# Stage two of a relational graph layer: fp32 products in place of split fp32r products

### What does this kernel compute?

```python
transformed = jnp.einsum('ni,rio->rno', h, weight)
msg = transformed[rel_type, src] * norm
out = jax.ops.segment_sum(msg, dst, num_segments=h.shape[0])
...
x = _layernorm(x + out, axis=-1)
```

### What does the change do?

Stage two runs in plain fp32. ScalarE evacuates a group once, into `a`; there is no lower part of the aggregate or of W; W is loaded straight to its place, with no wait between the 16 loads; each k-tile is one matmul of 256 columns in place of one of 512 and one of 256; and the residual is added in one step in place of two.

```diff
@@ -206,10 +204,8 @@
         z_out = sb("z_out", [P, F])
         flag_f = sb("flag_f", [1, 1])
         flag_i = sb("flag_i", [1, 1], I32)
-        w_raw = sb("w_raw", [P, 2, KH, F])
-        w_parts = sbf("w_parts", [P, R, KH, 2, F], F32R)
-        a_hi = sbf("a_hi", [P, 2, KH, R, SB], F32R)
-        a_lo = sbf("a_lo", [P, 2, KH, R, SB], F32R)
+        w = sbf("w", [P, R, KH, F])
+        a = sbf("a", [P, 2, KH, R, SB])
         fast.close()
 
         w_sb = sb("w_sb", [P, R, KH, F])
...
@@ -358,11 +350,8 @@
                 sp.wait_ge(edges_turned, b)
 
             def load_weights(n):
-                if n >= 2:
-
-                    sp.wait_ge(w_lower_made, n - 1)
-                sp.dma_start(w_raw[:, n % 2, :, :], weight[n, :, :].rearrange("(k p) n -> p k n", p=P)).then_inc(
-                    weights_in[n % 2], 16)
+                sp.dma_start(w[:, n, :, :], weight[n, :, :].rearrange("(k p) n -> p k n", p=P)).then_inc(
+                    weights_in, 16)
 
             edges = (src, dst, rel, norm_i)
             tails = [tail[a, :] for a in range(4)]
...
@@ -572,9 +561,7 @@
 
                 wait(dve, products_made, b, 1, -1)
                 wait(dve, own_rows_in, b, 16, -16)
-                dve.tensor_tensor(z_own[:, :], xr[:, :], ps_z[:, b % 2, 0:F], ALU.add).then_inc(upper_added, 1)
-                wait(dve, upper_added, b, 1, -1)
-                dve.tensor_tensor(z[:, :], z_own[:, :], ps_z[:, b % 2, F:2 * F], ALU.add).then_inc(residual_added, 1)
+                dve.tensor_tensor(z[:, :], xr[:, :], ps_z[:, b % 2, 0:F], ALU.add).then_inc(residual_added, 1)
                 wait(dve, residual_added, b, 1, -1)
                 dve.bn_stats(z_stat[:, :], z[:, :]).then_inc(variance_steps, 1)
                 wait(dve, variance_steps, b, 2, -3)
...
@@ -587,27 +574,10 @@
                 dve.tensor_scalar(z_out[:, :], z[:, :], z_mv[:, 0:1], z_rstd[:, :],
                                   ALU.subtract, ALU.mult).then_inc(rows_normalised, 1)
 
-            def lower_part(b, g):
-
-                for h in range(KH):
-
-                    wait(dve, a_upper_made, b, GROUPS * KH, KH * g + h + 1)
-                    at_g = slice(g * GN, (g + 1) * GN)
-                    dve.tensor_tensor(a_lo[:, b % 2, h, :, at_g],
-                                      ps_a[:, g % OPEN, h, :].rearrange("p (n r) -> p r n", r=R),
-                                      a_hi[:, b % 2, h, :, at_g].bitcast(F32), ALU.subtract).then_inc(
-                                          a_lower_made, 1)
-
             def tile_block(b, sums, products, rows_):
                 for t in range(CT):
                     if sums:
                         slot = ring_slot(b, t)
-                        if not products and t in WEIGHTS_AT:
-                            n = WEIGHTS_AT[t]
-
-                            dve.wait_ge(w_upper_made, n + 1)
-                            dve.tensor_tensor(w_parts[:, n, :, 1, :], w_raw[:, n % 2, :, :],
-                                              w_parts[:, n, :, 0, :].bitcast(F32), ALU.subtract).then_inc(w_lower_made, 1)
                         for ahead in prepared(b, t, KEYS):
                             keys(ahead)
                         for ahead in prepared(b, t, LATE):
...
@@ -620,12 +590,6 @@
                         dve.tensor_scalar(spread[:, slot, 0:(end - first) * R], iota[:, 0:(end - first) * R],
                                           key[:, b % SLOTS, t:t + 1], meta[:, b % SLOTS, 3, t:t + 1],
                                           ALU.is_equal, ALU.mult).then_inc(spreads_made, 1)
-                    for g in range(GROUPS):
-                        due = group_tiles[g][1] + EVAC_LAG + 1
-                        if sums and t == due:
-                            lower_part(b, g)
-                        if products and t == due - CT:
-                            lower_part(b - 1, g)
                     if rows_ and t == NORM_AT:
                         normalise(b)
 
...
@@ -692,19 +656,13 @@
 
                     wait(act, products_made, b, 1, -1)
                 for h in range(KH):
-                    act.activation(a_hi[:, b % 2, h, :, g * GN:(g + 1) * GN],
+                    act.activation(a[:, b % 2, h, :, g * GN:(g + 1) * GN],
                                    ps_a[:, g % OPEN, h, :].rearrange("p (n r) -> p r n", r=R),
-                                   ACT.Copy).then_inc(a_upper_made, 1)
+                                   ACT.Copy).then_inc(a_made, 1)
 
             def tile_block(b, sums, products, rows_):
                 for t in range(CT):
                     if sums:
-                        if not products and t in WEIGHTS_AT:
-                            n = WEIGHTS_AT[t]
-
-                            act.wait_ge(weights_in[n % 2], 16 * (n // 2 + 1))
-                            act.activation(w_parts[:, n, :, 0, :], w_raw[:, n % 2, :, :], ACT.Copy).then_inc(
-                                w_upper_made, 1)
                         for ahead in prepared(b, t, CONVERT):
                             convert_edges(ahead)
                         for ahead in prepared(b, t, COPY):
...
@@ -773,17 +731,14 @@
                 if n == 0:
                     if b == 1:
 
-                        pe.wait_ge(w_lower_made, R)
-
-                    wait(pe, a_lower_made, b, GROUPS * KH, 0)
+                        pe.wait_ge(weights_in, 16 * R)
+
+                    wait(pe, a_made, b, GROUPS * KH, 0)
 
                     wait(pe, residual_added, b, 1, -2)
 
-                zk, ak = ps_z[:, (b + 1) % 2, :], (b + 1) % 2
-                pe.matmul(zk, a_hi[:, ak, h, r, :], w_parts[:, r, h, :, :].rearrange("p a f -> p (a f)"),
-                          start=n == 0, stop=False, skip_group_check=True)
-                ins = pe.matmul(zk[:, 0:F], a_lo[:, ak, h, r, :], w_parts[:, r, h, 0, :],
-                                start=False, stop=n == KH * R - 1, skip_group_check=True)
+                ins = pe.matmul(ps_z[:, (b + 1) % 2, 0:F], a[:, (b + 1) % 2, h, r, :], w[:, r, h, :],
+                                start=n == 0, stop=n == KH * R - 1)
                 if n == KH * R - 1:
                     ins.then_inc(products_made, 1)
 
...
@@ -810,7 +765,7 @@
                             for g in groups:
                                 if group_tiles[g][0] == t:
 
-                                    wait(pe, a_lower_made, b, GROUPS * KH, KH * (g - OPEN) + h + 1)
+                                    wait(pe, a_made, b, GROUPS * KH, KH * (g - OPEN) + h + 1)
                             for g in groups:
                                 begin, stop = max(first, g * GN), min(end, (g + 1) * GN)
                                 ins = pe.matmul(
```

More of the change, by code:

```diff
@@ L115, in build @@
     SEEK_ROW, SEEK_GATHER, SEEK_EDGE, SEEK_TURN, SEEK_TABLE = 2, 5, 10, 11, 13
-    WEIGHTS_AT = {2 * n + 1: n for n in range(R)}
     WEIGHTS_BEFORE = 7
@@ L200, in build @@
         z = sb("z", [P, F])
-        z_own = sb("z_own", [P, F])
         z_stat = sb("z_stat", [P, 6])
@@ L299, in build @@
         tiles_summed = sem("tiles_summed")
-        a_upper_made = sem("a_upper_made")
         products_made = sem("products_made")
@@ L303, in build @@
         residual_added = sem("residual_added")
-        upper_added = sem("upper_added")
         variance_steps = sem("variance_steps")
@@ L320, in build @@
         optional_hits_summed = sem("optional_hits_summed")
-        w_upper_made = sem("w_upper_made")
-        w_lower_made = sem("w_lower_made")
-        a_lower_made = sem("a_lower_made")
+        a_made = sem("a_made")
         rows_in = [sem(f"rows_in{t}") for t in range(CT)]
-        weights_in = [sem(f"weights_in{n}") for n in range(2)]
+        weights_in = sem("weights_in")
         block = ctx.enter_context(nc.Block())
```

### Where does the old version spend its time?

One profiled execution on the slowest core, in us unless ns is written; L12 is line 12 of the kernel. 1 busy time (PEld: TensorE's weight loads), 2 busy tenths in 40 slices (PEclk: granted clock), 3 DMA queues, 4 the chain that ended last, 5 costly groups with the idle time before them and its releaser, 6 DMA issues.

```text
span 2499.9 us, 33116 instructions
## 1 busy us (share of the span) xinstructions
PE 2206.0 (88%) x12267; PEld 1927.5 (77%) x12267; DVE 1151.7 (46%) x2871; ACT 269.9 (11%) x559; POOL 1560.9 (62%) x1675
## 2 busy tenths in 40 slices
PE   5599889899888999989888998998899898989988
PEld 4478778778777878878777887887778787878777
DVE  4344444454444454444544454444445444444443
ACT  2011110111110111110101011101101111111110
POOL 6666666666666666666666666666666666666660
PEclk7799999999999999989999999998999999999999
DMA  4333333333333333333333333333333333333331
GB/s 138 103 97 97 100 93 98 93 99 96 93 92 100 96 94 96 98 92 97 93 101 94 98 94 99 97 97 92 99 96 96 96 99 97 96 97 98 96 93 21
DMA packets 107612, 238.86 MB, mean 96 GB/s; under 512 B 31109, under 2 KB 54705, under 8 KB 107455
## 3 DMA queue, kind: packets, MB, share of 16 engines
q0 software_dynamic: 79056, 215.91, 30.3%
q1 hardware_dynamic: 28398, 20.81, 2.9%
HBM read 230.14 MB, written 6.62 MB: 95 GB/s over the span
## 4 chain that ended last, share of the span: by engine, by line
PE 77%; issue 10%; another core or an unknown queue 6%; DVE 4%; ACT 2%; DMA 0%; SPq 0%; POOL 0%; POOLq 0%
PE ps_a L816 55%; PE ps_z L783 15%; PE ps_z L785 7%; DVE a_lo L596 3%; ACT a_hi L695 1%; DVE spread L620 1%; PE ps_m L767 1%; PE ps_m L753 0%; DMA raw<-in_edge_weight 0%; DMA rows<-in_x,idx 0%; SPq L352 0%; ACT raw_f L675 0%; DVE w_parts L609 0%; DVE key L549 0%
## 5 line engine op out<-in xcount | busy, mean ns | idle before, releaser
L446 POOL DMA_INDIRECT rows<-in_x,idx x1642 | 1553.8, 946 | 875.9 <-issue 442.6
L816 PE MATMUL ps_a<-spread,rows 128*128 128x128 f32 (+15 forms) x8820 | 1788.2, 335 | 204.0 <-issue 180.5
L816 PEld LDWEIGHTS ps_a<-spread,rows 128*128 128x128 f32 x8820 | 1370.1, 198 | 380.1 <-issue 241.1
L783 PE MATMUL ps_z<-w_parts,a_hi 128*128 128x512 f32 x1568 | 865.2, 554 | 48.7 <-DVE a_lo L596 27.9
L596 DVE TENSOR_TENSOR a_lo<-ps_a,a_hi 128x512 fp32r<-128x512 f32 x392 | 252.5, 686 | 1190.8 <-ACT a_hi L695 933.7
L620 DVE TENSOR_SCALAR spread<-ps_i,key,meta 128x272 f32<-128x272 f32 (+13 forms) x1715 | 753.4, 502 | 65.2 <-remote 37.9
L785 PE MATMUL ps_z<-w_parts,a_lo 128*128 128x256 f32 x1568 | 455.4, 290 | 16.6 <-issue 16.2
L695 ACT ACTIVATE a_hi<-ps_a 128x512 fp32r<-128x512 f32 x392 | 212.9, 595 | 1934.5 <-PE ps_a L816 1537.2
L783 PEld LDWEIGHTS ps_z<-w_parts,a_hi 128*128 128x128 f32 x1568 | 314.3, 200 | 90.3 <-DVE a_lo L596 33.0
L785 PEld LDWEIGHTS ps_z<-w_parts,a_lo 128*128 128x128 f32 x1568 | 315.3, 201 | 52.2 <-issue 29.0
L723 ACT ACTIVATE z_std<-z_mv,eps_col 128x1 f32<-128x1 f32 x49 | 14.4, 295 | 234.2 <-issue 147.8
(11 more groups left out here) (53 smaller groups left out, 132.2 us busy)
## 6 DMA issues: line engine op xcount, KB each, us to landing
rows<-in_x,idx POOLq DMA_INDIRECT x1642
xr<-in_x SPq DMA_DIRECT2D x48, 128.0 KB
out<-z_out SPq DMA_DIRECT2D x48, 128.0 KB
w_raw<-in_L_gnn_weight SPq DMA_DIRECT2D x16, 256.0 KB
raw<-in_src SPq DMA_DIRECT2D x48, 17.5 KB
raw<-in_dst SPq DMA_DIRECT2D x48, 17.5 KB
raw<-in_edge_type SPq DMA_DIRECT2D x48, 17.5 KB
raw<-in_edge_weight SPq DMA_DIRECT2D x48, 17.5 KB
```

What stands on the lines that cost most here:

```text
L446: pool.indirect_dma_start(rows[:, rows_slot(b, t), :], None, x, bass.IndirectOffsetOnAxis(ap=index, axis=0)).then_inc(rows_in[t], 16)
L783: pe.matmul(zk, a_hi[:, ak, h, r, :], w_parts[:, r, h, :, :].rearrange("p a f -> p (a f)"), start=n == 0, stop=False, skip_group_check=True)
L816: ins = pe.matmul(ps_a[:, g % OPEN, h, (begin - g * GN) * R:(stop - g * GN) * R], rows[:, rows_slot(b, t), h * P:(h + 1) * P], spread[:, s ...
```

### How long did it take before?

| what | value |
|---|---|
| time, median of 3 runs | 2507.52 us (2494.2 to 2508.94) |
| profiled execution | 2501.59 us, its span 2499.9 us |
| mean granted TensorE clock, share of full speed | 0.938 |
| TensorE matmul busy | 2206.0 us (88%) |
| VectorE / ScalarE / GpSimd busy | 1151.7 / 269.9 / 1560.9 us |
| chain by engine | PE 77%, issue 10%, another core or an unknown queue 6%, DVE 4%, ACT 2% |
| chain by line | stage one L816 55%, stage two L783 15% and L785 7%, a_lo L596 3% |
| stage two products | 1568 k-tiles, two matmuls each |
| a_lo, VectorE L596 | 392 of mean 686 ns, 252.5 us busy |
| a_hi, ScalarE L695 | 392 of mean 595 ns, 212.9 us busy |
| wait of GpSimd's gather for L816 | 318.6 us |

### What was predicted before the run?

TensorE was taken to bound the kernel where the change acts. From 2507 us, +130 for longer products, -45 for the lower parts and -10 at the start gave 2582 us, range 2535 to 2630 us.

### Faster or slower?

New time over old: 1.0040, so close to no change.

The changed kernel took 2516.39 us (median of 42 runs, 2489.69 to 2552.59), the kernel before 2500.15 us (median of 42, 2491.64 to 2513.99). The ratio is 1.0040, with a 95% interval of 1.0024 to 1.0057; it leaves out the executions of the changed kernel that lay over 1.5% above its fastest, so it is a little smaller than that of the medians. So the change costs 0.4%, some 10 us, where 75 us were forecast (2507 to 2582 us). The times of the changed kernel spread over 63 us and those of the kernel before over 22 us; no run shows why.

The account below looks back on a forecast made before the run.

Parts of the forecast that it names:

- The product costs 0.08 us more, 130 us in all: Stage two: the fp32 product takes 0.43 us a k-tile against 0.35 us for the pair, about +130 us over 1568 k-tiles.
- All of it on TensorE's path: Stage two: the whole +130 us of longer products was taken to lengthen TensorE's path and so the kernel.
- GpSimd waits 318.6 us for TensorE: GpSimd's row gathers: its 318.6 us of waits for TensorE were cited against gathers coming late at their own pitch.
- Some 45 us for a_lo off VectorE: VectorE's 252 us of lower parts, mostly off the path: removal saves most of some 50 us of TensorE waits, 45 us.
- About 10 us: First block: VectorE and ScalarE no longer wait for the weights (29.4 us, partly under other waits), saving about 10 us.
- The other side that was named: Rival: gathers come late at a fixed pitch, longer products fill gaps, about 2455 us; faster by over 1% had chance 0.05.
- the 50 us of waits for VectorE: TensorE's waits for lower parts, 27.9 us, and for spreads queued behind them, 22.2 us; the rival let them go.
- within 1%: Outcome class for the whole kernel: time within 1% of the kernel before, given a chance of 0.07.

### Why was the prediction wrong?

**The main cause.** The length of TensorE's stream is not what sets the length of a block here; GpSimd's row gathers are. With all of them issued, 33.5 a block at 1.25 us each, a block takes 49.7 us in the kernel before and 49.4 us in the changed one, and still 49.7 us with 188 us of TensorE's products left out. With 13 of 35 gathers left out it takes 41.2 us with the fp32r pair and 43.6 us with the fp32 product (2078.77 and 2189.58 us in all), TensorE 97% and 98% busy. Both streams fit into 49.5 us. So the longer products, which cost 110.8 us where TensorE sets the pace, mostly filled time in which it stood still or ran at half clock, and 0.4% of the time was left to see. In the profiled executions that room is the difference to the kernels with fewer gathers: 2499.9 - 2080.2 = 420 us before and 2498.4 - 2188.3 = 310 us after. The pace is not quite rigid: the time fell by under 1% when TensorE had 188 us less to stream, and it rose by 3.0% over that of the changed kernel when its products were cut into twice as many matmuls.

How the gathers hold TensorE back is not shown, nor do the runs take them apart from TensorE's 13 waits for their rows, which were left out with them. It does not run short of rows: in the trace of the kernel before, at each of 287 batches in blocks 5 to 45 GpSimd was at least 23 tiles ahead of TensorE. What the traces do show is that news of TensorE's work comes late, and that TensorE stalls, both below.

**"The product costs 0.08 us more, 130 us in all": right in itself.** The trace of the changed kernel has 0.43 us a product, and the two kernels with fewer gathers differ by 110.8 us, for products, waits and start together. The Trainium skill ("FP8 and Floating Point Precision", TensorE Precision Notes) gives true fp32 four passes through the array. By that rule, this case's traces agree: 1.69 ns a column is 4.06 cycles at 2.4 GHz, while the fp32r pair took 0.23 us for 512 columns, about one.

**"All of it on TensorE's path": this is the step that failed.** It took for granted that every us added to TensorE's stream is a us added to the kernel. It rested on the chain of waits, 77% TensorE, and on a busy share of 88%. Both counted slow time as work. The same matmuls were busy for 2206.0 us in the kernel before and for 2027.5 us where they were not held up. The chain goes back along the engine that happened to be running and here did not show the pace. Of the 130 us some 12 us came through: with the lower parts computed on both sides the longer products cost 0.5%. The plain test was to take work away from TensorE: with 188 us less of product columns (a_lo left out as well) the time fell by under 1%.

**That GpSimd waits 318.6 us for TensorE was held against a pace of the gathers: the reading that hid it.** Most of those waits ended late: GpSimd, and ScalarE too, learn late that a tile is done while gathers are issued at the full rate. The timeline of the kernel before, tile 26 of a block (the eight matmuls from 1230.85), whose end lets ScalarE evacuate a group (start us, us, engine, line, operation, idle before and releaser):

```profile
1230.85 1.47 PE L816 MATMUL ps_a<-spread,rows 128*128 128x32 f32 x8
...
1232.51 1.13 PE L816 MATMUL ps_a<-spread,rows 128*128 128x288 f32 x4
...
1235.41 1.29 PE L816 MATMUL ps_a<-spread,rows 128*128 128x304 f32 x4
...
1238.80 1.09 ACT L695 ACTIVATE a_hi<-ps_a 128x512 fp32r<-128x512 f32 x2 [16.16 <-PE ps_a L816]
```
The last of the eight ends at 1230.85 + 1.47 = 1232.32, yet ScalarE, with nothing else to do, starts at 1238.80, 6.5 us later. The same place with 13 gathers a block left out:

```profile
1223.77 1.47 PE L820 MATMUL ps_a<-spread,rows 128*128 128x32 f32 x8
...
1225.28 1.08 ACT L699 ACTIVATE a_hi<-ps_a 128x512 fp32r<-128x512 f32 x2 [11.46 <-PE ps_a L820]
```
The last matmul of the tile ends at 1225.24, and ScalarE starts at 1225.28. In the kernel before, over 40 blocks, the evacuation of the second group started 4.4 us after the recorded end of its tile on average, and those of the other three 1.4, 2.8 and 2.1 us after theirs; with fewer gathers it was 0.04 us for each of the four. GpSimd's own rows around the late one:

```profile
1232.96 0.95 POOL L446 DMA_INDIRECT rows<-in_x,idx  x1 [0.30 <-issue]
1234.21 0.95 POOL L446 DMA_INDIRECT rows<-in_x,idx  x1 [0.30 <-issue]
1235.46 0.95 POOL L446 DMA_INDIRECT rows<-in_x,idx  x1 [0.30 <-issue]
1236.71 0.94 POOL L446 DMA_INDIRECT rows<-in_x,idx  x1 [0.30 <-issue]
1237.96 0.95 POOL L446 DMA_INDIRECT rows<-in_x,idx  x1 [0.30 <-issue]
1242.57 0.94 POOL L446 DMA_INDIRECT rows<-in_x,idx  x1 [3.66 <-PE ps_a L816]
```
Five gathers at 1.25 us, then a stop of 3.66 us. By the kernel's order the gather behind the stop waits for tile 29 of TensorE's block, whose last matmul ended at 1235.41 + 1.29 = 1236.70 by the trace, before the stop even began; it starts at 1242.57. This is the rule and not the exception. In blocks 5 to 45 of the kernel before GpSimd was idle for over 0.5 us before 165 batches, and at 144 of them the tile that it waited for had ended before the stop began; with 13 gathers a block left out that was so at none of 265. So waits of both engines that look like slack are not. Waiting before each gather or before each seventh in place of each fifth does not help (0.7% and 2% slower), and a quarter of the bytes changes nothing (0.2%, within its interval): it comes with the gathers and not with what they move.

**"Some 45 us for a_lo off VectorE": wrong, it is worth nothing here.** With a_lo left out and the fp32r pair kept the kernel took 2513.25 us against 2515.10 us. TensorE's waits for VectorE sat in the room that the pace leaves, and in the changed kernel waits for ScalarE of 27.1 us took their place. They go with the late news too: with 13 gathers a block left out the products of the kernel before waited 2.8 us in all for a_lo, where it was 27.9 us.

**"About 10 us" at the start: not won here.** In the first 100 us TensorE was busy for 44.41 us, where it was 50.01 us, and its fourth block began at 205.9 us in place of 200.3 us. It waited 29.7 us once for a spread. With 13 gathers a block left out the fourth block of the changed kernel did begin earlier, at 159.5 us in place of 164.8 us, although two blocks had had the longer products by then. That the sixteen loads of W, now without waits between them, slow what the first block needs is a guess; no run took them apart.

**The clock.** In steady stretches the granted clock was 0.94 to 0.95 of 2.4 GHz before, 0.97 after, 0.91 with the shortest products and 1.00 in both kernels with fewer gathers: less idle time between the matmuls, fewer stretches at 1.2 GHz. So the filled time gave back part of its cost. The Trainium skill ("TensorE: Matmul & The Clock Gate", The HAM clock gate) says that the half clock is the default state and that activity releases it; by that rule, the traces agree.

**The other side that was named** was that longer products would only fill gaps that gathers leave, at about 2455 us. It is half of what the runs show: the longer products did fill gaps that go with the gathers. But no rows came late, as GpSimd was 23 or more tiles ahead, and its size was off: it let the 50 us of waits for VectorE go as well, and a fixed pace keeps those too. GpSimd's waits for TensorE, which were held against it, were no argument. A chance of 0.07 for "within 1%" was far too little for it.

### What carries over to other kernels?

An engine that is 88% busy, on 77% of the chain, is not shown to set the pace. Look whether another engine runs at a fixed distance, here GpSimd with a gather every 1.25 us, and then leave a part of its work out: 13 of 35 gathers less took 17% off the time. Adding its work and its waits up to the length of a block shows nothing, since the waits are what is left over. If another engine's signal ends a wait, check when that signal's work was done; a consumer that starts microseconds late means that its waits are no slack. To learn what a change on one engine can bring, first take a large piece of work off that engine and see whether the time moves at all.

### What did the runs show of the hardware that was not expected?

- While GpSimd issues gathers at the full rate, ScalarE and GpSimd go on late after TensorE's tiles: 4.4 us on average at the second group, over 6 us in the rows above, against 0.04 us in the rows with fewer gathers. With a quarter of the gathers' bytes (31 in place of 95 GB/s read) it was 4.3 us. Where on the chip the news is held is not shown.
- TensorE also stalls inside a tile with nothing to wait for. The timeline of the kernel before, single matmuls of one tile:

```profile
1201.25 0.37 PE L816 MATMUL ps_a<-spread,rows 128*128 128x144 f32 x1 [1.12 <-issue]
...
1202.65 0.28 PE L816 MATMUL ps_a<-spread,rows 128*128 128x144 f32 x1 [1.02 <-issue]
...
1203.37 0.43 PE L816 MATMUL ps_a<-spread,rows 128*128 128x64 f32 x2 [0.43 <-issue]
```
The first two start 1.4 us apart, with idle time before them that the profile calls issue. In the stretches read of the kernels with fewer gathers they are gone (97% and 98% busy). They crowd where GpSimd stops: between 200 and 2000 us of the kernel before TensorE was idle for 6% of the time in which one gather followed the last within 1.4 us, and for 28% of the rest. That they have the same origin as the late news fits, but no run separates the two.
- For the same columns in twice as many matmuls the changed kernel took 2602.16 us, 3.0% more: with gathers at full rate the number of TensorE's instructions counts. Of some 75 us, 20 us are the product's own length (0.445 for 0.432 us) and 50 us idle time without a wait, and why that grows is open.
